# A selective state space stage on one core: scanning channel pairs in two passes, with the B rows sent by DMA and the expert gathers moved into the loop

## The chip, the core and the metric

The kernel runs on one core of a Trainium2 chip. It has five engines that run their own instruction streams and meet at semaphores: TensorE (PE), VectorE (DVE), ScalarE (ACT), GpSimd (POOL) and SyncE (SP, which here only issues DMAs). The metric is the device time of one launch in microseconds; lower is better. Only one of the kernel's six stages is edited, the state space stage.

## The reference, cut to what matters

4096 tokens (two sequences of 2048) of width 256 pass through a gated loop, a mixture of experts with two experts for each token, the state space layer, and a second mixture. What the edited stage computes for each token, in float32, is this:

```
x  = x + sum of the two expert rows of the token, each times its weight
h  = rmsnorm(layernorm(x)) * norm_weight
xc, z = h @ in_proj.T                     # 512 channels each
xc = silu(causal convolution of xc over 4 tokens)
dt, Bm, Cm = xc @ x_proj.T                # 16, 16 and 16 numbers per token
dt = softplus(dt @ dt_proj.T + bias)
for each of 16 states n and each channel:
    H[n] = exp(dt * A[n]) * H[n] + dt * xc * Bm[n]      # along the tokens
y  = sum over n of H[n] * Cm[n], + D * xc, * silu(z)
x  = x + y @ out_proj.T
```

## The kernel before, in words

Channels lie on partitions: 512 channels are CI = 4 groups of 128. Tokens lie along the free dimension, in NB = 8 blocks of BT = 512, four blocks to a sequence; at blocks 0 and 4 the recurrence starts from zero. The stage has a prologue and a loop over the blocks. In both, the order of each engine's work is that of the Python loops written for it; nothing is scheduled, and every engine goes through its list in order.

**The loop.** Block b has N = 16 steps, one for each state n. A step makes for all four channel groups:

- ScalarE, `decays`: four exponentials into `DA` (two buffers);
- TensorE, `spread`: a bfloat16 matmul with a selection matrix `SEL` that lays row n of B on all 128 partitions, into the PSUM tile `bB`. The row was split into three bfloat16 parts by VectorE before (`split_bc`);
- VectorE, `half_step`, twice: the product dt * xc * B for two channel groups into the PSUM tile `DBU` (line 1602), then a scan along the tokens for each of the two (line 1609) into a state buffer `H` (ring of 4, four groups each);
- GpSimd: keeps the last token's state (`c_h`, line 1280) and multiplies `H` by row n of C (line 1283). The C rows go through DRAM and come back on all partitions by DMA, four rows at a time;
- TensorE, `add_up`, two steps behind: adds the product up in PSUM `y` by matmuls with the identity.

**Work for the next and the last block** is spread over the same steps. While block b is scanned, `normalise`, `turn`, `x_part`, `convolve`, `x_proj` and `dt_proj` make block b+1 ready; `low_part` and `step_size` (GpSimd, after steps 10 to 13) finish its softplus, `z_part` and `copy_z` make the gate of block b, and `add_skip`, `gate`, `out_part`, `add_out` complete block b-1. All projections share one PSUM bank `Q`.

**The prologue.** GpSimd gathers the expert rows of all eight blocks by indirect DMA (line 1241), eight transfers for a block. VectorE adds them to `X` (`add_experts`, lines 1537 and 1542), computes row statistics of blocks 0 and 1, and after the last gather of blocks 2 to 7 in one go. Only then stands the first `half_step` in its list.

Of the kernel before, what the change touches and what calls it, by code (L numbers as in the profile page):

```python
# [1139 lines left out]
def state_space(nc, g, X, r, ident):  # L1140
    DI = 2 * D
    CI = DI // P
    N = 16
    TAPS = 4
    RING = 4
    GROUP = 4
    GROUPS = N // GROUP
    with ExitStack() as stack:
        m_ = Memory(nc, stack, "ss")
        WI, WO = m_.sb("wi", [P, KD, 2 * DI]), m_.sb("wo", [P, CI, D])  # L1150
        WX, WT = m_.sb("wx", [P, CI, P]), m_.sb("wt", [N, DI])
# [3 lines left out]
        SEL = m_.sb("sel", [P, N], BF16)  # L1155
# [3 lines left out]
        REST = HN[:].rearrange("p (a t) d -> p a (t d)", a=2)  # L1159
        XR = m_.sb("xr", [P, CI, TAPS - 1 + BT])  # L1160
        two = lambda name, shape, dt=F32: [m_.sb(f"{name}{b}", shape, dt) for b in range(2)]

        HT, XC, DT, DTX, BC = two("ht", [P, KD, BT]), two("xc", [P, CI, BT]), two("dt", [P, CI, BT]), two("dtx", [P, CI, BT]), two("bc", [P, BT], BF16)
        ZS, LN1 = m_.sb("zs", [P, CI, BT]), m_.sb("ln1", [P, CI, BT])
        DA, CS = two("da", [P, CI, BT]), two("cs", [P, GROUP, BT])
        H = [m_.sb(f"h{b}", [P, CI, BT]) for b in range(RING)]
        Y = [[H[2 * h + k][:, 0:2].rearrange("p a (t d) -> p (a t) d", d=D) for k in range(2)] for h in range(2)]
        SL = [m_.sb(f"sl{h}", [P, TPB * r.K], I32) for h in range(2)]
        ROWS, BC2 = m_.sb("rows", [64, BT]), m_.sb("bc2", [P, BT], BF16)
        c_h = m_.sb("c_h", [P, N, CI])  # L1170
        c_rows = nc.dram_tensor("ss_c_rows", (NB, N, BT), F32).ap()
        y, DBU, bB = m_.ps("y", [P, CI, BT]), m_.ps("dbu", [P, 2, BT]), m_.ps("bB", [P, BT])
        Q = m_.ps("q", [P, BT])
        s = {n: m_.sem(n) for n in (
            "loaded", "sel_steps", "decay_done", "pre", "stats_ready", "steps", "h_done", "t_raw", "ht_done", "x_raw", "x_done",
            "z_raw", "z_done", "conv_done", "xc_done", "zs_done", "xp_raw", "bc1_done", "bc_done", "dt_raw", "u_done", "exp_done",
            "ln_done", "tail", "dt_done", "dtx_done", "spread", "da_done", "dbu_done", "scanned", "pr_done", "summed", "c_stored",
            "skip_done", "yz_done", "out_raw", "out_done", "copied", "half_added", "carried", "xr_done")}
        fetched, added, c_loaded = ([m_.sem(f"{n}{h}") for h in range(2)] for n in ("fetched", "added", "c_loaded"))
        starts_at = lambda b: b % SB == 0  # L1180

# [5 lines left out]
        with nc.Block() as block:  # L1187

            @block.sync
            def _(sp):  # L1190
# [31 lines left out]
            def _(pool):  # L1222
                pool.memset(SEL[:], 0.0).then_inc(s["sel_steps"], 1)  # L1223
                for part in range(1, 4):
                    pool.wait_ge(s["sel_steps"], part)
                    pool.affine_select(out=SEL[:], in_=SEL[:], compare_op=ALU.not_equal, fill=1.0, base=-32 * part,
                                       pattern=[[-1, N]], channel_multiplier=1).then_inc(s["sel_steps"], 1)
                for h in range(2):
                    pool.sem_inc(added[h], TPB)
                with pool.Fori(0, NB // 2) as i:  # L1230
                    for h in range(2):

                        pool.wait_ge(added[h], i * TPB + TPB)
                        pool.tensor_copy(SL[h][:], r.slot[:, bass.ds((i * 2 + h) * TPB, TPB), :].rearrange("p t k -> p (t k)"))\
                            .then_inc(s["copied"], 1)
                        pool.wait_ge(s["copied"], 1)
                        pool.sem_clear(s["copied"])
                        for j in range(TPB):
                            for k in range(r.K):
                                n = j * r.K + k  # L1240
                                pool.indirect_dma_start(Y[h][k][:, j], None, r.ys,
                                                        bass.IndirectOffsetOnAxis(ap=SL[h][:, n:n + 1], axis=0)).then_inc(fetched[h], 16)

                PER = 6

                def low_part(b, half):
                    ch = Chain(pool, s["tail"], b * PER + half * 3)
                    part = slice(2 * half, 2 * half + 2)
                    e, u = DTX[b % 2][:, part], DT[b % 2][:, part]
                    wait(pool, "exp_done", b + 1)  # L1250
                    ch.link(pool.tensor_scalar(REST, e, 1.0, 1.0, ALU.add, ALU.subtract))
                    ch.link(pool.tensor_tensor(REST, e, REST, ALU.subtract))
                    ch.link(pool.tensor_tensor(u, u, REST, ALU.add))
# [15 lines left out]
                for half in range(2):  # L1269
                    low_part(0, half)  # L1270
                for half in range(2):
                    step_size(0, half)
                for b in range(NB):
                    prep, tail = b < NB - 1, b > 0
                    for n in range(N):
                        q = b * GROUPS + n // GROUP
                        wait(pool, "scanned", (b * N + n + 1) * 2)
                        h = H[n % RING]
                        if prep and not starts_at(b + 1):
                            pool.tensor_copy(c_h[:, n, :], h[:, :, BT - 1]).then_inc(s["carried"], 1)  # L1280
                            wait(pool, "carried", (b - b // SB) * N + n + 1)
# [432 lines left out]
```

## Time and profile before

| | |
|---|---|
| median of 3 runs | 3592.16 us (3588.15 to 3596.85) |
| profiled execution | 3591.36 us |
| its span on the core | 3589.6 us |
| mean granted TensorE clock | 0.846 |
| busy in the span | PE 2618.9, DVE 2105.9, POOL 1234.1, ACT 1044.9 us |
| state space stage | about 1657 to 2949 us of the span |

The profile is one execution. A timeline row tells when an instruction (or a run of equal ones, x2) starts on its engine, how long it is busy and, in brackets, how long the engine stood idle ahead of it and what released it. The stage's own loop begins with the first row of line 1602 and ends with the last of line 1609. In the stretch 2000 to 2200 us VectorE is busy 184.36 of 200 us, TensorE 153.93, GpSimd 146.67 and ScalarE 99.54.

### The profile page before, as it was taken

The page shows a single profiled execution, that of the slowest core. Times are in us where ns is not written, and L with a number is a line of the kernel's source. Part 1 is how long each engine was busy: PE and PEld are TensorE (multiplying, and loading weights), DVE is VectorE, ACT ScalarE, POOL GpSimd, SP SyncE. Part 2 cuts the span into 40 slices and gives each one's busy share as a digit, 9 for nine tenths or more (in the row PEclk, how much of TensorE's full clock was granted, in tenths as well). Part 3 has the DMA queues.
Part 4 walks back from the last instruction along what each step waited for, and adds up shares of the span by engine and source line. Part 5 has one row for each costly group of instructions (what it writes and reads, how often), then busy time and mean ns, then how long its engine had stood idle before and what let it go on. Part 6 is the DMA issues. An engine that isn't in the chain of part 4 may idle for free. (4 is left out here: it accounts for less than half of the span.)

```text
span 3589.6 us, 38815 instructions
## 1 busy us (share of the span) xinstructions
PE 2618.9 (73%) x11942; PEld 1793.3 (50%) x11942; DVE 2105.9 (59%) x3889; ACT 1044.9 (29%) x1613; POOL 1234.1 (34%) x689
## 2 busy tenths in 40 slices
PE   5655299761599999994266777767778668956993
PEld 2222166561499999994022332333323325636993
DVE  8999778364121112213698998998989963231221
ACT  4444122100111111111345545455455322101110
POOL 1222144305100000003658678687686740021003
PEclk8767699955799999997578988888889888978996
DMA  4110100001699999995200000000101000007995
GB/s 161 64 64 32 40 12 18 12 1 66 215 333 330 332 331 332 332 334 175 71 24 24 36 24 36 24 35 24 36 24 36 35 18 0 0 31 258 330 332 173
DMA packets 299023, 426.74 MB, mean 119 GB/s; under 512 B 23728, under 2 KB 197168, under 8 KB 294848
## 3 DMA queue, kind: packets, MB, share of 16 engines
q1 hardware_dynamic: 264384, 377.58, 31.4%
q0 software_dynamic: 9216, 25.18, 2.2%
q10 hardware_dynamic: 25344, 23.08, 1.9%
q8 instruction: 31, 0.51, 0.1%
q14 instruction: 48, 0.39, 0.0%
HBM read 362.58 MB, written 63.18 MB: 119 GB/s over the span
## 5 line engine op out<-in xcount | busy, mean ns | idle before, releaser
L1283 POOL TENSOR_TENSOR ss_h<-ss_h,ss_cs 128x2048 f32<-128x2048 f32 x128 | 579.0, 4525 | 89.7 <-DVE ss_h L1609 81.7
L1353 PE MATMUL ss_y<-ss_h,all_ident 128*128 128x512 f32 x1024 | 534.0, 671 | 27.9 <-POOL ss_h L1283 27.8
L1068 DVE TENSOR_TENSOR experts_in<-experts_sil,experts_pU 128x512 f32<-128x512 f32 x176 | 121.1, 688 | 665.4 <-PE experts_pU L1005 665.4
L1609 DVE TENSOR_TENSOR_SCAN ss_h<-ss_da,ss_c_h,ss_dbu 128x512 f32<-128x512 f32 x384 | 470.7, 1268 | 46.6 <-ACT ss_da L1479 40.7
L1353 PEld LDWEIGHTS ss_y<-ss_h,all_ident 128*128 128x128 f32 x1024 | 222.1, 220 | 314.7 <-issue 278.4
L1479 ACT ACTIVATE ss_da<-ss_dt,ss_decay 128x512 f32<-128x512 f32 x512 | 326.5, 711 | 178.2 <-POOL ss_dt L1259 90.7
L1005 PE MATMUL experts_pG<-experts_xt,experts_wg 128*128 128x128 f32 x2816 | 346.6, 277 | 0.0
L1005 PE MATMUL experts_pU<-experts_xt,experts_wu 128*128 128x128 f32 x2816 | 344.4, 276 | 0.0
L1014 PE MATMUL experts_pY<-experts_wd,experts_in 128*128 128x256 f32 x1408 | 332.7, 379 | 0.0
L1005 PEld LDWEIGHTS experts_pG<-experts_xt,experts_wg 128*128 128x128 f32 x2816 | 331.8, 193 | 0.1
L1602 DVE TENSOR_TENSOR ss_dbu<-ss_dtx,ss_bB 128x1024 f32<-128x1024 f32 x256 | 314.4, 1228 | 28.9 <-PE ss_bB L1345 1.2
L1005 PEld LDWEIGHTS experts_pU<-experts_xt,experts_wu 128*128 128x128 f32 x2816 | 330.0, 193 | 0.0
L1031 ACT ACTIVATE experts_xt<-experts_pT 128x256 f32<-128x256 f32 x176 | 67.6, 384 | 733.8 <-PE experts_pT L995 730.4
L1345 PE MATMUL ss_bB<-ss_bc,ss_sel 128*128 128x512 bf16 x128 | 55.5, 434 | 301.8 <-DVE ss_dbu L1602 301.5
L1014 PEld LDWEIGHTS experts_pY<-experts_wd,experts_in 128*128 128x128 f32 x1408 | 254.2, 190 | 27.3
L1223 POOL MEMSET ss_sel<- 128x16 bf16 x1 | 0.1, 112 | 732.6 <-POOLq L109 732.6
L218 PE MATMUL gl_bank<-gl_xt,gl_w 128*128 128x512 f32 x384 | 201.9, 690 | 37.7 <-DVE gl_neg L313 26.4
L1345 PEld LDWEIGHTS ss_bB<-ss_bc,ss_sel 128*128 128x128 bf16 x128 | 12.6, 98 | 391.0 <-issue 391.0
L995 PE MATMUL experts_pT<-all_ident,experts_xr 128*128 128x128 f32 x352 | 69.0, 278 | 177.4 <-DMA experts_xr<-moe_xs 177.3
L1044 ACT ACTIVATE experts_sil<-experts_pG 128x512 f32<-128x512 f32 x176 | 105.1, 597 | 257.3 <-PE experts_pG L1005 257.3
L1300 PE MATMUL ss_q<-ss_ht,ss_wi 128*128 128x512 f32 x256 | 167.8, 791 | 16.4 <-issue 8.5
L1061 DVE TENSOR_SCALAR experts_y<-experts_pY 128x256 f32<-128x256 f32 x176 | 74.8, 425 | 177.6 <-PE experts_pY L1014 177.6
(298 smaller groups left out, 3886.4 us busy)
## 6 DMA issues: line engine op xcount, KB each, us to landing
experts_wg<-in_w SPq DMA_DIRECT2D x128, 512.0 KB, 4.3
experts_wu<-in_w SPq DMA_DIRECT2D x128, 512.0 KB, 5.6
experts_wd<-in_wo SPq DMA_DIRECT2D x128, 512.0 KB, 6.7
ss_cs<-ss_c_rows SPq DMA_DIRECT2D x32, 1024.0 KB, 4.6
experts_wg<-in_gate_up SPq DMA_DIRECT2D x48, 512.0 KB, 4.7
experts_wu<-in_gate_up SPq DMA_DIRECT2D x48, 512.0 KB, 5.9
experts_wd<-in_down SPq DMA_DIRECT2D x48, 512.0 KB, 7.1
experts_xr<-moe_xs SPq DMA_DIRECT2D x176, 128.0 KB, 3.8
```

The lines of the kernel that those rows point to most:

```text
L218: mm = pe.matmul(bank[n % RING][:], W[:, k, f * D + c * P:f * D + (c + 1) * P], XT[:, k], start=(k == 0), stop=(k == KD - 1))
L1005: mm = pe.matmul(out[t.two][:, f * P:(f + 1) * P], w[t.b][:, k, f * P:(f + 1) * P], XT[t.two][:, k], start=(k == 0), stop=(k == KD - 1))
L1014: mm = pe.matmul(pY[t.two][:, 0:D], IN[t.two][:, f], WD[t.b][:, f], start=(f == 0), stop=(f == FS - 1))
L1044: nc.scalar.activation(SIL[t.two][:].rearrange("p f t -> p (f t)"), pG[t.two][:], ACT.Silu)\
L1061: nc.vector.tensor_scalar(Y[t.b][:], pY[t.two][:, 0:D], 1.0, None, ALU.mult).then_inc(s["y_done"], 1)
L1068: nc.vector.tensor_tensor(IN[t.two][:].rearrange("p f t -> p (f t)"), SIL[t.two][:], pU[t.two][:], ALU.mult)\
L1283: pool.tensor_tensor(h[:], h[:], CS[q % 2][:, n % GROUP].unsqueeze(1).to_broadcast([P, CI, BT]), ALU.mult)\
L1300: mm = pe.matmul(out, w[:, k, col:col + P], rhs[:, k], start=(k == 0), stop=(k == chunks - 1))
L1353: mm = pe.matmul(y[:, c], ident[:], H[n % RING][:, c], start=(n == 0), stop=(n == N - 1))
L1479: ins = A_(DA[n % 2][:, c], DT[b % 2][:, c], ACT.Exp, scale=DECAY[:, c, n:n + 1])
L1602: V.tensor_tensor(DBU[:], DTX[b % 2][:, part], bB[:].unsqueeze(1).to_broadcast([P, 2, BT]), ALU.mult)\
L1609: ins = V.tensor_tensor_scan(H[n % RING][:, c], DA[n % 2][:, c], DBU[:, c % 2], first, ALU.mult, ALU.add)
```

## The change

A block now goes through its 16 states twice, once for channel groups 0 and 1, then for groups 2 and 3: 32 steps k of half the width. `scan(b, k)` on VectorE is what one `half_step` was. Of the rest:

- `H` is a ring of 6 half-size buffers, `DA` of 3, `y` half as large; `Q` is two banks, given out in turn by a table of rounds (`AT_PE`).
- B rows: `SEL`, `spread` and `split_bc` are gone. B and C rows are stored to DRAM together; each pair of rows is read back by two broadcast DMAs (`BS`, ring of 2, and `CS`, ring of 3), in each pass again, and ScalarE copies a B row into one of two PSUM tiles `bB` for each step (`copy_b`).
- `low_part` loses its first GpSimd instruction, which two ScalarE activations replace (`exponential`, `rounded`). For block 0 the tail is on VectorE (`first_steps`).
- Prologue: only blocks 0 and 1 are gathered, added and given statistics. Blocks 2 to 7 follow in the loop of blocks 0, 2 and 4: gathers after GpSimd's steps 7, 9, 16 and 18, `add_experts(b + 2)` after scan 14, `add_experts(b + 3)` after scan 23, `row_stats(b + 2, 2)` after scan 27.

```diff
-    RING = 4
-    GROUP = 4
+    RING, DECAYS, BANKS = 6, 3, 2
+    GROUP = 2
+    B_RING, C_RING = 2, 3
...
+                for b in range(NB):                              # GpSimd
+                    prep, tail, fetch = b < NB - 1, b > 0, b in (0, 2, 4)
+                    for k in range(STEPS):
+                        times_c(b, k)
+                        if tail and k == 4:
+                            gate(b - 1)
+                        if fetch and k in (7, 9):
+                            gather(b + 2, range(k - 7, k - 5))
+                        if fetch and k in (16, 18):
+                            gather(b + 3, range(k - 16, k - 14))
+                        if prep and k in (23, 24):
+                            low_part(b + 1, k - 23)
+                        if prep and k in (25, 26):
+                            step_size(b + 1, k - 25)
...
+                    for k in range(STEPS):                       # TensorE
+                        if b * STEPS + k >= LAG:
+                            add_up(b * STEPS + k - LAG)
...
+                        if prep and k in (3, 5, 7, 9):
+                            x_part(b + 1, (k - 3) // 2)
+                        if tail and k in (7, 9):
+                            out_part(b - 1, (k - 7) // 2)
+                        if prep and 15 <= k < 15 + CI:
+                            dt_proj(b + 1, k - 15)
+                        if 26 <= k < 26 + CI:
+                            z_part(b, k - 26)
...
+                def copy_b(b, k):                                # ScalarE
+                    step = b * STEPS + k
+                    q = step // GROUP
+                    act.wait_ge(b_loaded[q % B_RING], 16 * (q // B_RING + 1))
+                    wait(act, "dbu_done", step - 1)
+                    A_(bB[step % 2][:], BS[q % B_RING][:, step % GROUP], ACT.Copy).then_inc(s["b_copied"], 1)
...
+                            copy_b(b, k + 1)
+                            decays(b, k + 1)
...
+                        if prep and 16 <= k < 16 + CI:
+                            copy_dt(b + 1, k - 16)
+                        if prep and k == 20:
+                            exponential(b + 1)
+                        if prep and k == 21:
+                            logarithm(b + 1)
+                        if prep and k == 22:
+                            rounded(b + 1)
+                        if 27 <= k < 27 + CI:
+                            copy_z(b, k - 27)
+                        if k == 31:
+                            silu_z(b)
...
+                    for k in range(STEPS):                       # VectorE
+                        scan(b, k)
+                        if tail and k == 2:
+                            add_skip(b - 1, 1)
+                        if k == N + 2:
+                            add_skip(b, 0)
+                        if prep and k in (5, 7, 9, 11):
+                            convolve(b + 1, (k - 5) // 2)
+                        if tail and k in (8, 10):
+                            add_out(b - 1, (k - 8) // 2)
+                        if fetch and k == 14:
+                            add_experts(b + 2)
+                        if fetch and k == 23:
+                            add_experts(b + 3)
+                        if fetch and k == 27:
+                            row_stats(b + 2, 2)
```

On ScalarE, the end of block 0 before (`ss_zs` is the gate's z, `ss_da` the decays, `ss_q` the projection bank):

```order
L1479 ACTIVATE ss_da0<-ss_dt0,ss_decay 128x512 [waits ss_scanned,ss_dt_done]
L1479 ACTIVATE ss_da0<-ss_dt0,ss_decay 128x512 x3
L1469 ACTIVATE ss_zs<-ss_q 128x512 [waits ss_z_raw] x2
L1479 ACTIVATE ss_da1<-ss_dt0,ss_decay 128x512 [waits ss_scanned,ss_dt_done]
L1479 ACTIVATE ss_da1<-ss_dt0,ss_decay 128x512 x3
L1473 ACT_TABLE_LOAD
```

and now, from `copy_z(0, 2)` to the gate's silu at the block's last step:

```order
L1476 ACTIVATE ss_zs<-ss_q0 128x512 [waits ss_z_raw,ss_tail]
L1495 ACTIVATE ss_bB1<-ss_bs1 128x512 [waits ss_dbu_done,ss_b_loaded1]
L1487 ACTIVATE ss_da1<-ss_dt0,ss_decay 128x512 [waits ss_scanned,ss_dt_done]
L1487 ACTIVATE ss_da1<-ss_dt0,ss_decay 128x512
L1476 ACTIVATE ss_zs<-ss_q1 128x512 [waits ss_z_raw,ss_tail]
L1495 ACTIVATE ss_bB0<-ss_bs0 128x512 [waits ss_dbu_done,ss_b_loaded0]
L1487 ACTIVATE ss_da2<-ss_dt1,ss_decay 128x512 [waits ss_scanned,ss_dt_done]
L1487 ACTIVATE ss_da2<-ss_dt1,ss_decay 128x512
L1480 ACT_TABLE_LOAD
L1480 ACTIVATE ss_zs<-ss_zs 128x2048 [waits ss_z_done]
```

A copy of z, which waits for TensorE and for GpSimd's `low_part` ("ss_tail"), now stands between the B copies of following scans.

On GpSimd, around `low_part` of block 1 before:

```order
L1283 TENSOR_TENSOR ss_h2<-ss_h2,ss_cs0 128x2048 [waits ss_c_loaded0,ss_carried]
L1251 TENSOR_SCALAR ss_hn<-ss_dtx1 128x1024 [waits ss_exp_done]
L1252 TENSOR_TENSOR ss_hn<-ss_dtx1,ss_hn 128x1024 [waits ss_tail]
L1253 TENSOR_TENSOR ss_dt1<-ss_dt1,ss_hn 128x1024 [waits ss_tail]
L1280 COPY ss_c_h<-ss_h3 128x4 [waits ss_scanned,ss_tail]
```

and now, after steps 24 and 25:

```order
L1295 TENSOR_TENSOR ss_h<-ss_h,ss_cs0 128x1024 [waits ss_c_loaded0,ss_carried]
L1267 TENSOR_TENSOR ss_zs<-ss_dtx1,ss_zs 128x1024 [waits ss_rest_done]
L1269 TENSOR_TENSOR ss_dt1<-ss_dt1,ss_zs 128x1024 [waits ss_tail]
L1292 COPY ss_c_h<-ss_h 128x2 [waits ss_scanned]
L1295 TENSOR_TENSOR ss_h<-ss_h,ss_cs0 128x1024 [waits ss_c_loaded0,ss_carried]
L1276 TENSOR_TENSOR ss_dt1<-ss_dt1,ss_xr 128x1024 [waits ss_tail,ss_ln_done]
```

Each pair of full-width softplus instructions now follows a step of half the width.

## Rows read from the trace of the kernel before

**Rows 1.** Waits of VectorE in the loop: engine, tile, line, releaser, us in total, times, longest.

```profile
DVE ss_h L1609 <- ACT ss_da L1479: 51.6, 30, 6.3
```

**Rows 2.** Timeline: start us, us, engine, line, operation, tiles, count; first, middle, last scans.

```profile
1795.43 1.23 DVE L1602 TENSOR_TENSOR ss_dbu<-ss_dtx,ss_bB 128x1024 f32<-128x1024 f32 x1
...
2052.30 1.23 DVE L1602 TENSOR_TENSOR ss_dbu<-ss_dtx,ss_bB 128x1024 f32<-128x1024 f32 x1
...
2056.15 1.23 DVE L1602 TENSOR_TENSOR ss_dbu<-ss_dtx,ss_bB 128x1024 f32<-128x1024 f32 x1
...
2921.52 2.45 DVE L1609 TENSOR_TENSOR_SCAN ss_h<-ss_da,ss_c_h,ss_dbu 128x512 f32<-128x512 f32 x2
```

**Rows 3.** Timeline of the prologue, all engines; idle before and releaser in brackets.

```profile
1659.63 1.02 POOL L1241 DMA_INDIRECT ss_h<-moe_ys,ss_sl  x1 [0.90 <-POOL ss_sl L1234]
...
1671.31 1.67 DVE L1537 SCALAR_TENSOR_TENSOR all_x<-ss_h,moe_weight,all_x 128x256 f32<-128x256 f32 x4 [2.79 <-DMA ss_h<-moe_ys,ss_sl]
...
1685.69 2.71 DVE L76 BATCH_NORM_STATS2 ss_stats<-all_x 128x6 f32<-128x256 f32 x8
...
1697.05 2.08 ACT L1430 ACTIVATE ss_hn<-all_x,ss_shift,ss_rstd 128x256 f32<-128x256 f32 x4 [28.86 <-DVE ss_shift L1560]
...
1703.03 3.78 PE L1300 MATMUL ss_q<-ss_ht,ss_wi 128*128 128x512 f32 x4 [0.78 <-issue]
...
1710.65 3.78 PE L1300 MATMUL ss_q<-ss_ht,ss_wi 128*128 128x512 f32 x4 [3.84 <-DVE ss_xc L1570]
...
1751.33 2.07 PE L1340 MATMUL ss_q<-ss_rows,ss_wt 16*128 16x512 f32 x2 [1.36 <-issue]
```

**Rows 4.** Timeline before the first scan, VectorE beside GpSimd.

```profile
1764.72 5.83 DVE L1542 SCALAR_TENSOR_TENSOR all_x<-ss_h,moe_weight,all_x 128x256 f32<-128x256 f32 x4
...
1767.88 2.40 POOL L1253 TENSOR_TENSOR ss_dt<-ss_dt,ss_hn 128x1024 f32<-128x1024 f32 x1
...
1770.66 7.94 DVE L76 BATCH_NORM_STATS2 ss_stats<-all_x 128x6 f32<-128x256 f32 x24
...
1781.43 2.34 POOL L1261 TENSOR_TENSOR ss_dtx<-ss_dt,ss_xc 128x1024 f32<-128x1024 f32 x1
...
1781.50 2.30 DVE L62 TENSOR_SCALAR ss_tmp<-ss_mv 128x24 int32<-128x24 int32 x1
```

**Rows 5.** Timeline of GpSimd inside the loop.

```profile
2054.12 2.38 POOL L1252 TENSOR_TENSOR ss_hn<-ss_dtx,ss_hn 128x1024 f32<-128x1024 f32 x1
...
2056.58 2.35 POOL L1253 TENSOR_TENSOR ss_dt<-ss_dt,ss_hn 128x1024 f32<-128x1024 f32 x1
...
2058.99 0.19 POOL L1280 COPY ss_c_h<-ss_h 128x4 f32<-128x4 f32 x1
```

**Rows 6.** Timeline of ScalarE inside the loop.

```profile
2054.11 0.60 ACT L1469 ACTIVATE ss_zs<-ss_q 128x512 f32<-128x512 f32 x1 [4.36 <-PE ss_q L1300]
...
2057.17 1.28 ACT L1473 ACT_TABLE_LOAD   x1
...
2058.46 1.91 ACT L1473 ACTIVATE ss_zs<-ss_zs 128x2048 f32<-128x2048 f32 x1
...
2899.53 1.32 ACT L1479 ACTIVATE ss_da<-ss_dt,ss_decay 128x512 f32<-128x512 f32 x2
```

**Rows 7.** Timeline of TensorE inside the loop.

```profile
2073.29 5.40 PE L1353 MATMUL ss_y<-ss_h,all_ident 128*128 128x512 f32 x8 [3.70 <-POOL ss_h L1283]
...
2140.32 3.62 PE L1368 MATMUL ss_q<-ss_wo,ss_dtx 128*128 128x256 f32 x16
```

**Rows 8.** Groups by line and shape: busy us, mean ns, idle before, releasers.

```profile
L1570 DVE SCALAR_TENSOR_TENSOR ss_q<-ss_xr,ss_conv_w,ss_q 128x512 f32<-128x512 f32 x64 | 47.8, 746 | 17.8 <-ACT ss_q L1440 10.6 <-issue 6.1
...
L1581 DVE TENSOR_SCALAR ss_bc<-ss_q 128x512 bf16<-128x512 f32 x8 | 5.5, 692 | 0.3
```

**Rows 9.** DMA issues of the loop: count, KB each, median us to landing.

```profile
ss_cs<-ss_c_rows SPq DMA_DIRECT2D x30, 1024.0 KB, 4.6
```

**Rows 10.** Timeline of VectorE at the end of the stage.

```profile
2948.02 0.69 DVE L1594 TENSOR_TENSOR all_x<-all_x,ss_q 128x512 f32<-128x512 f32 x1 [3.81 <-PE ss_q L1368]
```

More of the change, by code:

```diff
@@ L1166, in state_space @@
[L1166 to L1169, printed above, removed]
+        LN1 = XR[:, :, TAPS - 1:]
+        ring = lambda name, shape, n=2: [m_.sb(f"{name}{b}", shape) for b in range(n)]
+        HT, XC, DT, DTX = ring("ht", [P, KD, BT]), ring("xc", [P, CI, BT]), ring("dt", [P, CI, BT]), ring("dtx", [P, CI, BT])
@@ L1182, in wait, with rounds_at @@
+        def rounds_at(b, k):
+            return [(kind, b + d, i) for kind, d, i in AT_PE.get(k, ()) if 0 <= b + d < NB]
+        rounds = first_block + [q for b in range(NB) for k in range(STEPS) for q in rounds_at(b, k)] + [("out", NB - 1, 0), ("out", NB - 1, 1)]
+        number = {q: n for n, q in enumerate(rounds)}
+        bank = lambda kind, b, i=0: Q[number[kind, b, i] % BANKS]
         def wait(engine, name, value):
@@ L1230, in _ @@
[L1230 to L1242, printed above, removed]
@@ L1244, in _, with gather @@
-                PER = 6
+                def gather(b, tiles):
+                    if b > 1:
+                        wait(pool, "added", TPB * b)
+                    for j in tiles:
+                        for k in range(r.K):
+                            t = b * TPB + j
+                            pool.indirect_dma_start(Y[buffer_of(b)][:, j, k], None, r.ys,
+                                                    bass.IndirectOffsetOnAxis(ap=r.slot[:, t, k:k + 1], axis=0))\
+                                .then_inc(fetched[buffer_of(b)], 16)
@@ L1246, in low_part @@
                 def low_part(b, half):
-                    ch = Chain(pool, s["tail"], b * PER + half * 3)
                     part = slice(2 * half, 2 * half + 2)
[L1249 to L1253, printed above, removed]
+                    wait(pool, "rest_done", b + 1)
@@ L1295, in _, with acquire, project @@
                 pe.wait_ge(s["loaded"], LOADED)
-                pe.wait_ge(s["sel_steps"], 4)
-                def project(out, w, col, rhs, chunks):
+                def acquire(kind, b, i=0):
+                    n = number[kind, b, i]
+                    if n >= BANKS:
+                        before, b0, i0 = rounds[n - BANKS]
+                        name, per = FREES[before]
+                        wait(pe, name, b0 * per + i0 + 1)
+                    return bank(kind, b, i)
+                def project(out, w, col, rhs, chunks, m=P):
@@ L1365, in out_part, with z_part @@
+                    out = acquire("dt", b, c)
+                    pe.matmul(out[:], WT[:, c * P:(c + 1) * P], ROWS[0:N, :], start=True, stop=True).then_inc(s["dt_raw"], 1)
+                def z_part(b, c):
+                    out = acquire("z", b, c)
+                    project(out[:], WI, DI + c * P, HT[b % 2], KD).then_inc(s["z_raw"], 1)
+                def out_part(b, half):
+                    wait(pe, "yz_done", b * CI + CI)
+                    out = acquire("out", b, half)
                     for j in range(2):
@@ L1414, in _ @@
+                for n in range(LAG, 0, -1):
+                    add_up(NB * STEPS - n)
                 out_part(NB - 1, 0)
@@ L1553, in row_stats @@
+                def row_stats(b, count):
+                    a, e = b * TPB, (b + count) * TPB
+                    wait(dve, "added", e)
+                    v, d, q, t = var[:, a:e], rstd[:, a:e], rms[:, a:e], tmp[:, a:e]
+                    norm_stats(nc, pre, lambda j: X[:, a + j], stats[:, a:e], mv[:, a:e], d, t, 1e-5, var=v)
                     pre.link(V.tensor_tensor(v, v, d, ALU.mult))
```

449 lines of the change are left out of this document (199 added, 250 removed).

## The prediction, as made before the changed kernel ran

> **What bounds the kernel now.** I looked first at who waits for whom in the state space stage, then at VectorE's timeline, since there it is the engine that hardly ever stands. The loop runs from the first product at 1795.4 us to the end of the last scan at 2921.5 + 2.45 = 2924.0 us: 1128.5 us [rows 2]. VectorE waits in it 51.6 us for decays [rows 1]; all other time it works. Its unit is one product of 1.23 us and two scans of 2.45 us, one unit each 3.85 us [rows 2], and there are 8 x 32 = 256 of them. TensorE, GpSimd and ScalarE have slack in the mean; they matter where they make VectorE late. The reader is to see that whatever is put into VectorE's list in the loop is paid in full, and what leaves the prologue is gained in full.
>
> **The change part by part.** The number of 3.85 us units is the same; two passes alone change nothing on VectorE.
>
> *The prologue.* Gathers are issued one per 1.25 us from 1659.6 on, and the first block's rows are added from 1671.3, about 2 us behind its last issue [rows 3]. Without the selection matrix and the slot copy the first issue comes some 2 us earlier, so the adding starts at about 1669.1. Adding is two groups of 1.67 us, 3.3 us. The statistics of 8 tiles took from 1685.7 to 1697.0 = 11.3 us, of which the first pass over the tiles 2.71 us; for 4 tiles I take 9.7 us. So `normalise(0)` starts at 1682.1 and not at 1697.0. Then the input projection: with one bank each channel group took 1710.65 - 1703.03 = 7.6 us, of which TensorE 3.8 [rows 3]; with two banks the groups follow at about 3.85 us, so 3 x 3.8 = 11.4 us less (less 1.5 for `add_experts(1)` between them). x_proj is unchanged; the split of B, C ahead of `dt_proj` goes (4 x 0.69 = 2.8 us [rows 8], and one copy, 0.6), and dt_proj goes at TensorE's 2.07 us and not at 3.4: 4 us. By that the exponential ends at about 1728.7. Now come Identity 1.91, table load 1.28, logarithm 1.91, Identity 1.91 [rows 6] = 7.0, then `first_steps`, 8 instructions of 1024 elements, 1.23 us each as the product of that size: 10 us. First product at 1745.8: **49.6 us earlier**. The 25 us of statistics of the other 24 tiles, which stood on VectorE's path, are gone from here.
>
> *VectorE's list in the loop.* Off: seven splits, 7 x 2.77 = 19.4 us [rows 8], and the last half of an `add_skip` that moves behind the end, 1.3 us. The old waits for decays go too, 51.6 us [rows 1], since their causes move; new waits are counted apart. On: six `add_experts`, 6 x 3.3 = 19.6, and three statistics of 8 tiles, 3 x 11.3 = 33.9 us [rows 3].
>
> *Sharing with GpSimd.* In the prologue before, the four additions of line 1542 took 5.83 us beside GpSimd's two-input instructions, against 1.67 for four alone [rows 3, 4]; a tiny line 62 lasted from 1781.50 to 1783.80, exactly until GpSimd's instruction of 1781.43 ended; the statistics' first pass ran at 7.94/24 us each, undisturbed [rows 4]. So VectorE gets in about one such instruction for each of GpSimd's, 2.35 us. The Trainium skill ("SBUF — State Buffer", the glossary's shared port pair) says that the two engines arbitrate for one pair of ports, that the lock is held for a whole instruction and the loser fully blocks; by this rule, the trace agrees. It speaks against this change, as three jobs on that pair move from a quiet prologue to beside a GpSimd that works nearly all the time; without it the sum below would be 49 us less. Product and scan read PSUM for one operand and run beside GpSimd at their usual time [rows 2].
> `add_experts(b + 2)` after scan 14 meets one multiplication by C: +2.2 us. `add_experts(b + 3)` after scan 23 meets it and `low_part`, three instructions: +6. The statistics after scan 27 meet GpSimd's arrears (below) for 10 us, in which some 7 of 37 small steps pass: +8.2. Together 16.4 a fetching block, **49 us**.
>
> *GpSimd's arrears.* A step costs it 0.27 + 2.4 = 2.67 us, a `low_part` or `step_size` half 4.87 [rows 5], VectorE a step 3.85. From the end of scan 23 (t = 0) GpSimd ends: step 23 at 2.7, low 7.5, 24 at 10.2, low 15.1, 25 at 17.8, size 22.5, 26 at 25.2, size 29.9, 27 at 32.6; scan 27 ended at 15.4. The ring of 6 just holds. But z_part(3) stands on TensorE behind `add_up` of step 27 (1.8 to 3.6 us; eight matmuls took 5.40 after an idle of 3.7, as many columns 3.62 without it [rows 7]), then 1.9 us itself; copy_z(3) on ScalarE stands behind z_part(3), and behind copy_z(3) the B copy for the next block's scan 0. That copy ends at 32.6 + 3.6 + 1.9 + 0.6 + 0.6 = 39.4, where VectorE wants it at 30.8: product 1.23 and scans, end 43.2 against 34.7, 8.6 us late. Behind it come silu_z and two table loads, 1.28 + 1.91 + 1.28 [rows 6], ahead of the next decays, another 2.7. So **11.3 us** in each of blocks 1, 3, 5, 6: 45.2. In fetching blocks the statistics cover it, block 7 has no `low_part`.
>
> *ScalarE at steps 19 to 23.* From scan 18's end: `add_skip` 1.3, the waiting `add_up` 3.6, dt_proj(3) 1.0, copies of dt 1.4 = 7.3; B copy and decays 0.6 + 1.3; exponential and Identity 3.8; 0.6 + 1.3; table and logarithm 3.2; B copy 0.6: 18.9. VectorE would want this B copy at 16.7; the decays after a table load follow at 21.5, scan 23 ends at 24.0 and not at 20.6. **3.4 us** in 7 blocks: 23.8.
>
> *The output projection.* out_part(0) shares its bank with x_part(1), so starts after convolve(1), 2.2 us [rows 8] after scan 7; 3.6 to 5.4 us [rows 7] against 3.85 of scan 8: 0.7. out_part(1) stands behind x_part(3), which waits for convolve(2): 3.3 + 3.6 + 0.2 after it, against 3.85: 3.4. Together **4.1 us** in 6 blocks: 24.6.
>
> *The B and C rows.* Not in the trace before is a transfer of 512 KB; one of 1024 KB landed in 4.6 us [rows 9], and half of it should not take longer. A pair of B rows is asked for when the copies of the pair two before are done, some 4 steps (15 us) ahead of its use, also where the C load ahead of it in SyncE's queue waits for GpSimd. So I take nothing, and less than nothing it can't be, as no wait is named for the rows of C now; the other end is 128 pairs late by 1 us each, 128 us, which only landings of over 15 us bring. The B copies themselves (0.6 us beside 1.3 us of decays [rows 6], in a step of 3.85) lie beside VectorE's work.
>
> *The gathers.* In blocks 0, 2 and 4 GpSimd issues four times four of them, 5 us each time [rows 3]. It loses 5 us and gains 3.85 - 2.67 = 1.2 us a step, so it is level again by steps 14 and 23, and the ring of 6 covers a lag of two steps: nothing.
>
> *The end.* After the last scan 24.7 us passed [rows 2, 10]. Now half-size steps: 2.7 + 2.7, two skips 1.4, gates 1.6, out_part 5.4, 3.6 in the other bank at once, 0.7: 18.0. **6.7 us** less.
>
> **The sum.** Loop: 1128.5 - 51.6 - 19.4 - 1.3 + 19.6 + 33.9 + (49.2 + 45.2 + 23.8 + 24.6 = 142.8) = 1252.5, 124.0 more. Total 3591.4 - 49.6 + 124.0 - 6.7 = 3659 us. The profiled 3591.4 stands 0.8 us below the median, so this needs no correction.
>
> **The rivals.**
> (a) GpSimd is not in arrears: the place is step 27's multiplication, and the point from which it decides is whether it ends within about 6 us of scan 27 and not 17. Then z is never late (-45.2), the statistics run free (-24.6), the second add_experts meets one instruction and not three (-11.4): 3659 - 81 = 3578 us, faster. For it: GpSimd loses a 3.6 us instruction of each half of `low_part`. Against: the remaining ones are measured at 2.4 us, and 4 x (2.67 + 4.87) doesn't fit in 4 x 3.85.
> (b) No mutual exclusion worth the name in the loop, as GpSimd's gaps let VectorE in: 3659 - 49 = 3610 us. Against it are five rows of the prologue.
> (c) TensorE falls to the low clock between steps: its duty falls to 1.8 of 3.85 us. Then add_up and z_part take twice the time: +3.7 at the boundary, +3.6 for the outputs, in 6 blocks +43: 3702 us. For it: 5.40 after a short idle; against: the self-correction, as slow matmuls leave no idle time.
> (d) The opposite, every chain at the high clock: -1.8 x 4, -1.9 x 7, -2.4 x 6 = -35: 3624 us, which I count as the low side of the forecast.
>
> **How the numbers follow.** Forecast 0.72, with 3620 to 3690 of its own; (a) 0.13; (b) 0.05; (c) 0.10. A change of under 0.2%, 7 us, can hardly be told from none in this kernel. Faster is (a) where it comes in full: 0.13; same 0.05, slips of (a) and of the forecast's low side; slower the rest, 0.82. The range goes from just above (a)'s time to (c): 3582 to 3704.
>
> **What would show it.** The first product near 1746 us of the span; statistics in the loop of about 19 us, with single small instructions of 2.3 us; VectorE waiting for ScalarE at the start of blocks 2, 4, 6 and 7 by some 11 us, with ScalarE's z copies waiting for TensorE and that for GpSimd; waits for TensorE at the second `add_out`. The forecast is wrong if VectorE's idle time in the loop is under 50 us, or if the small instructions keep 0.2 us there.

## The result, and the profile after

The changed kernel takes 3632.56 us (median of 4 runs, 3631.59 to 3636.11), the kernel before 3590.15 us beside it: a ratio of 1.0119, 95% interval 1.0100 to 1.0138, so 1.2% slower. The forecast was 3659 us, in a range of 3582 to 3704. The profiled execution took 3636.1 us, 3.5 above that median; its span is 3634.4 us, 44.8 more than before, at nearly the same mean granted clock (0.847).

First the bounds of the prologue's last part, of the loop and of the stage, from VectorE's timeline (columns as in [rows 2]).

```profile
1728.70 1.22 DVE L1594 TENSOR_TENSOR ss_zs<-ss_dtx,ss_zs 128x1024 f32<-128x1024 f32 x1 [15.90 <-ACT ss_zs L1470]
...
1738.54 1.22 DVE L1620 TENSOR_TENSOR ss_dbu<-ss_dtx,ss_bB 128x1024 f32<-128x1024 f32 x1
```
```profile
2975.25 2.45 DVE L1627 TENSOR_TENSOR_SCAN ss_h<-ss_da,ss_c_h,ss_dbu 128x512 f32<-128x512 f32 x2
...
2994.46 0.69 DVE L1612 TENSOR_TENSOR all_x<-all_x,ss_q 128x512 f32<-128x512 f32 x1 [2.77 <-PE ss_q L1367]
```

The stage began at 1654.8 us (before: 1657.1). The first product stands at 1738.5 instead of 1795.4 [rows 2], so the prologue takes 83.8 us and not 138.3; 16 us of that VectorE waits for `rounded(0)`, whose release starts `first_steps`. The loop now ends at 2977.7 and takes 1239.2 us, against 1128.5; the end of the stage takes 17.5 us and not 24.7. Before and behind the stage 4.0 us less passed. -54.6 + 110.7 - 7.3 - 4.0 = +44.8.

So the loop is what lost. VectorE's waits in it:

```profile
engine line waited for: us in total, times, longest us
DVE ss_dbu L1620 <- ACT ss_bB L1495: 46.8, 28, 4.4
DVE all_x L1612 <- PE ss_q L1367: 25.6, 13, 3.8
DVE ss_h L1627 <- ACT ss_da L1487: 15.6, 11, 1.4
```

Before it waited 54.4 us: 51.6 for decays [rows 1], which the prediction took for all, and 2.8 for three other things, 1.2 of them for the B row that then came from TensorE. Now it waits 88.9 us (these three and two more of 0.5 and 0.4), most of it for a B copy (`ss_bB`) that ScalarE made late, and 25.6 us for the output projection. No wait of ScalarE or GpSimd in the loop is put down to a load of B or C rows. By place VectorE's waits are three. This is the end of block 1, all engines:

```profile
2044.44 2.34 POOL L1295 TENSOR_TENSOR ss_h<-ss_h,ss_cs 128x1024 f32<-128x1024 f32 x1
...
2046.42 1.23 DVE L1620 TENSOR_TENSOR ss_dbu<-ss_dtx,ss_bB 128x1024 f32<-128x1024 f32 x1 [4.19 <-ACT ss_bB L1495]
...
2046.83 0.30 PEld L1376 LDWEIGHTS ss_y<-ss_h,all_ident 128*128 128x128 f32 x2 [2.78 <-POOL ss_h L1295]
...
2048.65 1.88 PE L1332 MATMUL ss_q<-ss_ht,ss_wi 128*128 128x512 f32 x4
...
2050.65 0.60 ACT L1476 ACTIVATE ss_zs<-ss_q 128x512 f32<-128x512 f32 x1 [3.07 <-PE ss_q L1332]
...
2051.15 0.60 ACT L1495 ACTIVATE ss_bB<-ss_bs 128x512 f32<-128x512 f32 x1
...
2051.83 1.23 DVE L1620 TENSOR_TENSOR ss_dbu<-ss_dtx,ss_bB 128x1024 f32<-128x1024 f32 x1 [1.70 <-ACT ss_bB L1495]
```

The row of 2044.44 is GpSimd's multiplication of step 27, while VectorE is already waiting to begin scan 31. It ends at 2046.8, and then one row releases the next: `add_up`, z_part(3), copy_z(3) at 2050.65, the B copy at 2051.15, VectorE's product at 2051.83 after 1.70 us of idle time. The 4.19 us at 2046.42, ahead of scan 31, are the same chain with copy_z(2). Behind silu_z and its two table loads VectorE waits 1.24 and 1.42 us more. So block 1's end costs 8.55 us, and the four places of this kind (after blocks 1, 3, 5 and 6) cost 32.7 us.

The second place is scans 22 and 23 (in blocks 0 and 4 scan 21 too), first ScalarE, then VectorE:

```profile
1997.90 0.69 ACT L1453 ACTIVATE ss_dtx<-ss_q,ss_dt_b 128x512 f32<-128x512 f32 x1 [6.88 <-PE ss_q L1355]
...
2000.80 1.90 ACT L1458 ACTIVATE ss_dtx<-ss_dtx 128x2048 f32<-128x2048 f32 x1
...
2007.70 1.91 ACT L1466 ACTIVATE ss_xr<-ss_dtx 128x2048 f32<-128x2048 f32 x1
2009.51 0.58 ACT L1495 ACTIVATE ss_bB<-ss_bs 128x512 f32<-128x512 f32 x1
```
```profile
2005.22 1.23 DVE L1620 TENSOR_TENSOR ss_dbu<-ss_dtx,ss_bB 128x1024 f32<-128x1024 f32 x1 [1.05 <-ACT ss_bB L1495]
...
2010.18 1.23 DVE L1620 TENSOR_TENSOR ss_dbu<-ss_dtx,ss_bB 128x1024 f32<-128x1024 f32 x1 [1.25 <-ACT ss_bB L1495]
2012.83 2.45 DVE L1627 TENSOR_TENSOR_SCAN ss_h<-ss_da,ss_c_h,ss_dbu 128x512 f32<-128x512 f32 x2 [1.41 <-ACT ss_da L1487]
```

ScalarE stands 6.88 us for dt_proj(3), then has the exponential, an Identity and the logarithm (the first starts at 2000.80, the last at 2007.70), with the B copies between them: VectorE waits 1.05 + 1.25 + 1.41. Over seven blocks this place costs 29.7 us.

The third is the output projection of the second half, TensorE and then VectorE:

```profile
1951.16 2.60 PE L1332 MATMUL ss_q<-ss_ht,ss_wi 128*128 128x512 f32 x4 [3.29 <-DVE ss_xc L1584]
1953.55 4.71 PE L1367 MATMUL ss_q<-ss_wo,ss_dtx 128*128 128x256 f32 x16
```
```profile
1958.29 0.69 DVE L1612 TENSOR_TENSOR all_x<-all_x,ss_q 128x512 f32<-128x512 f32 x1 [3.66 <-PE ss_q L1367]
```

`x_part` (line 1332) starts when the convolution (line 1584) has freed a bank, the output projection (line 1367) stands behind it, and VectorE, one scan later, waits 3.66 us for that.

What VectorE does beside GpSimd shows in durations, not in waits. After scan 23 and scan 27 of block 0:

```profile
1846.65 5.84 DVE L1554 SCALAR_TENSOR_TENSOR all_x<-ss_y,moe_weight,all_x 128x256 f32<-128x256 f32 x4
1852.41 3.75 DVE L1559 SCALAR_TENSOR_TENSOR all_x<-ss_y,moe_weight,all_x 128x256 f32<-128x256 f32 x4
...
1870.76 2.69 DVE L76 BATCH_NORM_STATS2 ss_stats<-all_x 128x6 f32<-128x256 f32 x8
...
1874.48 2.31 DVE L62 TENSOR_SCALAR ss_tmp<-ss_mv 128x8 int32<-128x8 int32 x1
1876.83 2.09 DVE L63 TENSOR_SCALAR ss_rstd<-ss_tmp 128x8 int32<-128x8 int32 x1
...
1889.62 0.17 DVE L1575 SCALAR_TENSOR_TENSOR ss_shift<-ss_mv,ss_rstd 128x8 f32<-128x8 f32 x1
```

Eight additions take 9.5 us, of which 3.3 are their own [rows 3]; the statistics take 19.0 us, with single instructions of 8 columns at 2.31 and 2.09 us, as line 62 in [rows 4]. The additions after scan 14 take 5.3 us. All loop work of this kind takes 1239.2 - 88.9 - 1053.7 = 96.6 us, where 1053.7 is VectorE's loop without it (measured in e8_all_front below). Taken directly, from the end of the scan ahead of each job to the start of the product behind it, they are 33.4 us in each of blocks 0, 2 and 4 or 100.2 together. I take the difference of 3.6 us to be bookkeeping: the idle time of a row holds the ordinary gap ahead of an instruction too, and this loop has more waits than that of e8_all_front.

### The profile page after: what moved, and what is told of

Same layout as the page of the kernel before. It is cut to its first block and busy times, and to the rows that moved or that the text cites. A ratio compares the mean times of both kernels' runs of the same rounds, so it can differ in the third digit from the quotient of the medians.

```text
span 3634.4 us, 39811 instructions
## 1 busy us (share of the span) xinstructions
PE 2603.9 (72%) x11814; PEld 1764.0 (49%) x11814; DVE 2147.4 (59%) x3979; ACT 1203.8 (33%) x1870; POOL 1189.7 (33%) x878
## 5 line engine op out<-in xcount | busy, mean ns | idle before, releaser
L1376 PE MATMUL ss_y<-ss_h,all_ident 128*128 128x512 f32 x1024 | 591.1, 717 | 381.1 <-POOL ss_h L1295 288.6
L1295 POOL TENSOR_TENSOR ss_h<-ss_h,ss_cs 128x1024 f32<-128x1024 f32 x256 | 602.4, 2354 | 114.0 <-DVE ss_h L1627 98.5
L1376 PEld LDWEIGHTS ss_y<-ss_h,all_ident 128*128 128x128 f32 x1024 | 210.8, 221 | 727.3 <-POOL ss_h L1295 420.3
L1627 DVE TENSOR_TENSOR_SCAN ss_h<-ss_da,ss_c_h,ss_dbu 128x512 f32<-128x512 f32 x384 | 470.7, 1268 | 17.9 <-ACT ss_da L1487 11.3
L1620 DVE TENSOR_TENSOR ss_dbu<-ss_dtx,ss_bB 128x1024 f32<-128x1024 f32 x256 | 314.1, 1227 | 68.6 <-ACT ss_bB L1495 46.8
L1487 ACT ACTIVATE ss_da<-ss_dt,ss_decay 128x512 f32<-128x512 f32 x512 | 338.1, 708 | 2.3 <-DVE ss_dt L1599 2.0
L1495 ACT ACTIVATE ss_bB<-ss_bs 128x512 f32<-128x512 f32 x256 | 152.2, 594 | 298.2 <-DVE ss_dbu L1620 298.2
L1332 PE MATMUL ss_q<-ss_ht,ss_wi 128*128 128x512 f32 x256 | 139.1, 672 | 25.6 <-DVE ss_xc L1584 24.8
L218 PEld LDWEIGHTS gl_bank<-gl_xt,gl_w 128*128 128x128 f32 x384 | 83.3, 222 | 150.9 <-issue 116.4
```

The lines of the kernel that those rows point to most:

```text
L218: mm = pe.matmul(bank[n % RING][:], W[:, k, f * D + c * P:f * D + (c + 1) * P], XT[:, k], start=(k == 0), stop=(k == KD - 1))
L1295: pool.tensor_tensor(h, h, CS[q % C_RING][:, step % GROUP].unsqueeze(1).to_broadcast([P, 2, BT]), ALU.mult)\
L1332: mm = pe.matmul(out, w[:, k, col:col + m], rhs[:, k], start=(k == 0), stop=(k == chunks - 1))
L1376: mm = pe.matmul(y[:, c], ident[:], H[step % RING][:, c], start=(n == 0), stop=(n == N - 1))
L1487: ins = A_(DA[step % DECAYS][:, c], DT[b % 2][:, 2 * pair + c], ACT.Exp, scale=DECAY[:, 2 * pair + c, n:n + 1])
L1495: A_(bB[step % 2][:], BS[q % B_RING][:, step % GROUP], ACT.Copy).then_inc(s["b_copied"], 1)
```

## The experiments

All start from the changed kernel (3632.6 us). Each was timed 4 to 12 times beside the kernel before; a ratio is to that kernel, with its 95% interval. A line `...` in a diff stands for lines left out.

**e1_step_late: GpSimd's second softplus half apart from the first.**

```diff
-                        if prep and k in (25, 26):
-                            step_size(b + 1, k - 25)
+                        if prep and k in (27, 31):
+                            step_size(b + 1, (k - 27) // 4)
```

> step_size moved from GpSimd's steps 25, 26 to 27, 31. The changed kernel stands at 3632.6 us. Theory (GpSimd's arrears after four jobs in a row hold the z copies on ScalarE, and through them the B copies): the multiplication of step 27 ends 9.5 us earlier, the waits at the start of blocks 2, 4, 6 and 7 fall from 31.3 us together to the 11 us that silu_z's table loads make, and in fetching blocks the statistics meet some two instructions of GpSimd less (-4.7 us three times): 3632.6 - 20 - 14 = 3598 us. Rival (the B copies are late because ScalarE has one job more in each step, whatever GpSimd does): the same waits remain, 3625 to 3635 us.

Measured: 3593.4 us, ratio 1.0013 (1.0004 to 1.0022), 39 us less by a move of four GpSimd instructions. VectorE's idle rows from scan 21 of block 1 to scan 2 of block 2 are now

```profile
1996.07 1.23 DVE L1620 TENSOR_TENSOR ss_dbu<-ss_dtx,ss_bB 128x1024 f32<-128x1024 f32 x1 [0.36 <-ACT ss_bB L1495]
...
2001.54 1.23 DVE L1620 TENSOR_TENSOR ss_dbu<-ss_dtx,ss_bB 128x1024 f32<-128x1024 f32 x1 [1.76 <-ACT ss_bB L1495]
...
2006.51 1.23 DVE L1620 TENSOR_TENSOR ss_dbu<-ss_dtx,ss_bB 128x1024 f32<-128x1024 f32 x1 [1.25 <-ACT ss_bB L1495]
2009.16 2.45 DVE L1627 TENSOR_TENSOR_SCAN ss_h<-ss_da,ss_c_h,ss_dbu 128x512 f32<-128x512 f32 x2 [1.42 <-ACT ss_da L1487]
...
2048.42 2.45 DVE L1627 TENSOR_TENSOR_SCAN ss_h<-ss_da,ss_c_h,ss_dbu 128x512 f32<-128x512 f32 x2 [0.80 <-PE ss_y L1376]
```

The first four belong to scans 21 to 23 and are left; at the block's start only 0.80 us for the ring of state buffers remains. The four places that had 32.7 us keep 2.2. The expectation left 11 us there for silu_z's table loads: they went too, so without the delay by GpSimd ScalarE's lead covers them. The statistics took 4.0 us less, three times. For the block starts the rival, a ScalarE with too much to do, is out; the waits at scans 21 to 23, which this move doesn't touch, are e4's matter.

**e2_front: gathers, additions and statistics back in the prologue.**

```diff
-        buffer_of = lambda b: 1 if b == 1 else 0
-        uses_of = lambda b: 1 if b < 2 else b
+        buffer_of = lambda b: b % 2
+        uses_of = lambda b: b // 2 + 1
...
+                for b in range(2, NB):
+                    add_experts(b)
+                row_stats(2, NB - 2)
                 first_steps()
```

The lines left out issue all gathers in GpSimd's prologue and take gathers, additions and statistics out of the loop.

> All gathers, additions and statistics back in the prologue, two buffers in turn; the loop is otherwise that of the changed kernel. Theory (work put into the loop costs its own time plus 16 us of blocking by GpSimd in each fetching block, and the prologue gets dearer by the gathers only): loop -3 x (17.8 + 16.1) = -101.8, but blocks 0, 2, 4 then show the boundary wait that the statistics covered, +8.5 x 3 = +25; first product from 1738.5 to about 1772, +33: 3632.6 - 44 = 3589 us. Rival (VectorE and GpSimd don't block each other to speak of in the loop, the extra is elsewhere): loop -53 + 25, prologue +33: 3638 us.

Measured: 3616.2 us, 1.0083 (1.0070 to 1.0097): between the two. The loop went from 1239.2 to 1165.9 us (1793.6 to 2959.5), 73.3 less where 76.8 were worked out, and block 0's end has the late B copy that the statistics had covered:

```profile
1929.10 1.23 DVE L1621 TENSOR_TENSOR ss_dbu<-ss_dtx,ss_bB 128x1024 f32<-128x1024 f32 x1 [6.18 <-ACT ss_bB L1496]
```

What was mis-sized is the prologue: the first product stands 55 us later and not 33 (as the stage began 2.4 us earlier, the prologue itself is 57.4 us longer). Its statistics of 24 tiles begin only after the last gather and stand ahead of `first_steps`:

```profile
1766.22 7.94 DVE L76 BATCH_NORM_STATS2 ss_stats<-all_x 128x6 f32<-128x256 f32 x24
...
1793.61 1.22 DVE L1621 TENSOR_TENSOR ss_dbu<-ss_dtx,ss_bB 128x1024 f32<-128x1024 f32 x1
```

**e3_out_later: the output projection at steps 11 and 12, add_out at 13 and 14.**

```diff
-                        if tail and k in (7, 9):
-                            out_part(b - 1, (k - 7) // 2)
+                        if tail and k in (11, 12):
+                            out_part(b - 1, k - 11)
-                        if tail and k in (8, 10):
-                            add_out(b - 1, (k - 8) // 2)
+                        if tail and k in (13, 14):
+                            add_out(b - 1, k - 13)
```

> out_part moved from TensorE's steps 7 and 9 to 11 and 12, add_out from 8 and 10 to 13 and 14; banks follow. Theory (the output projection starts behind a convolution whose bank it gets, with one scan of cover): VectorE's waits for TensorE at add_out, 25.5 us in the loop, nearly all go, perhaps 3 us come back at x_proj: 3632.6 - 22 = 3610 us. Rival (TensorE is simply slow there, at the low clock, and needs the same time elsewhere): 3625 to 3635 us.

Measured: 3612.1 us, 1.0065 (1.0053 to 1.0077). The waits for TensorE at line 1612 are two, 8.5 us, and both lie behind the last scan. The loop is 25.2 us shorter; in the profile 3.3 of that went into a longer prologue. The other waits are nearly unchanged:

```profile
DVE ss_dbu L1620 <- ACT ss_bB L1495: 48.0, 28, 5.1
...
DVE all_x L1612 <- PE ss_q L1367: 8.5, 2, 5.7
```

**e4_dt_early: dt_proj(3) at step 17, ahead of the waiting add_up.**

```diff
-                 18: [("dt", 1, 3)], 26: [("z", 0, 0)], ...
+                 17: [("dt", 1, 2), ("dt", 1, 3)], 26: [("z", 0, 0)], ...
-                        if prep and k == 20:
+                        if prep and k == 19:
                             exponential(b + 1)
+                        if prep and k == 20:
+                            plus_one(b + 1)
```

The lines left out move `dt_proj` and `copy_dt` accordingly and split the Identity (`plus_one`) from the exponential.

> dt_proj(3) goes before the add_up that waits for add_skip, copy_dt(3) one step earlier, the exponential at step 19 with its Identity at step 20. Theory (dt_proj(3) stands behind the waiting add_up, and exponential, Identity and logarithm in a row eat ScalarE's lead): the waits of 3.7 to 5.2 us at scans 22 and 23 go in 7 blocks, 29 us together: 3632.6 - 26 = 3607 us. Rival (ScalarE is short of time in steps 18 to 23 whatever the order): 3620 to 3635 us.

Measured: 3609.1 us, 1.0058 (1.0046 to 1.0070). The waits for ScalarE fell from 46.8 + 15.6 to 27.1 + 5.7 us, those at scans 21 to 23 are gone and the block starts are as before:

```profile
DVE ss_dbu L1628 <- ACT ss_bB L1498: 27.1, 12, 4.2
DVE ss_h L1635 <- ACT ss_da L1490: 5.7, 4, 1.4
```

**e5_add22: the second addition ahead of low_part.**

```diff
-                        if fetch and k == 23:
+                        if fetch and k == 22:
                             add_experts(b + 3)
```

> add_experts(b + 3) after scan 22 and not 23, so ahead of GpSimd's low_part. Theory (an addition waits once for each two-input instruction that GpSimd has in its queue): that job meets one such instruction and not three, -4.1 us three times, and covers ScalarE's late B copy, -3 us three times; but the statistics after scan 27 then begin with GpSimd 17 us behind and not 13, +3.5 us three times: 3632.6 - 10 = 3622 us, with the job at 5.4 us in the trace and not 9.5, and the statistics at 22 us and not 19. Rival (the additions are slow for another reason, such as late gathers): the job stays at 9.5 us, time 3628 to 3636 us.

Measured: 3624.1 us, 1.0089 (1.0075 to 1.0104). In block 0:

```profile
1842.00 3.74 DVE L1554 SCALAR_TENSOR_TENSOR all_x<-ss_y,moe_weight,all_x 128x256 f32<-128x256 f32 x4
1845.67 1.66 DVE L1559 SCALAR_TENSOR_TENSOR all_x<-ss_y,moe_weight,all_x 128x256 f32<-128x256 f32 x4
...
1865.66 2.69 DVE L76 BATCH_NORM_STATS2 ss_stats<-all_x 128x6 f32<-128x256 f32 x8
...
1887.77 1.23 DVE L1620 TENSOR_TENSOR ss_dbu<-ss_dtx,ss_bB 128x1024 f32<-128x1024 f32 x1
```

The eight additions take 5.3 us and not 9.5; the statistics, in front of a GpSimd further behind, 22.1 and not 19.0. The cost goes by what GpSimd has in its queue. That is against the rival, by which the job would have stayed at 9.5 us.

**e6_more_dma: half as much DMA traffic again.**

```diff
+                    sp.dma_start(EXTRA[:].rearrange("p n t -> p (n t)"),
+                                 bc_rows[b, row:row + GROUP].rearrange("n t -> (n t)").partition_broadcast(P))\
+                        .then_inc(s["extra"], 16)
```

A wait left out here holds each of these DMAs until the one before it has landed.

> For each pair of rows a third broadcast DMA of 512 KB is issued into a buffer that nothing reads, half as much traffic again in the loop. Theory (B and C rows come well ahead of their use, so the DMA route costs nothing): the same within 3 us of the changed kernel, 3630 to 3636 us. Rival (the added DMA traffic, to SBUF or in SyncE's queue, is part of what the changed kernel lost): slower in proportion, by 10 us or more, 3643 us and up.

Measured: 3633.8 us, 1.0117 (1.0100 to 1.0134), and VectorE's waits are the same to 0.1 us. The loop moves 204 MB and not 138, which is against the rival; that the two streams of the changed kernel cost nothing follows from this and from the missing waits for them, not from a run without them:

```profile
ss_bs<-ss_bc_rows SPq DMA_DIRECT2D x125, 512.0 KB, 3.6
ss_extra<-ss_bc_rows SPq DMA_DIRECT2D x125, 512.0 KB, 4.9
ss_cs<-ss_bc_rows SPq DMA_DIRECT2D x125, 512.0 KB, 3.7
```

**e7_all and e8_all_front: the moves together.**

> The four moves together (step_size at 27 and 31, out_part at 11 and 12, dt_proj(3) before the waiting add_up, add_experts(b + 3) after scan 22), gathers in the loop. If the causes are separate, the savings add up: 3632.6 - 39.2 (measured) - 20.5 (measured) - 23.5 (measured) - 10 = 3539 us. If they share a cause (ScalarE's lead), each hides part of another: 3560 us or more.

> The first three moves, with all gathers, additions and statistics in the prologue as in e2_front. From its measured 3616.2: the waits at the block starts, 8 us in each of 7 blocks, go (-56), and as measured alone -20.5 and -23.5: 3516 us, faster than with the gathers in the loop, because 48 us of blocking are absent there and the prologue costs 55 more against 53.5 of own work. Rival (the prologue's 55 us outweigh it once the loop has no other waits): 3540 us or more, slower than e7_all.

The first holds the moves of e1, e3, e4 and e5; the second those of e1, e3 and e4 on top of e2. Measured: e7_all 3541.2 us, 0.9861 (0.9845 to 0.9878), e8_all_front 3511.9 us, 0.9777 (0.9763 to 0.9791). The times lie 2 and 4 us from the sums of the savings (3539 and 3516), where a shared cause would have left 3560 us or more: the causes are separate in the main. VectorE's waits in the loop of e8_all_front:

```profile
DVE ss_h L1636 <- ACT ss_da L1491: 3.7, 4, 1.4
DVE ss_h L1636 <- PE ss_y L1376: 1.8, 2, 1.4
DVE ss_dbu L1629 <- DVE ss_h L1636: 1.5, 3, 0.5
DVE ss_dbu L1629 <- ACT ss_bB L1499: 1.4, 3, 0.5
```

Its loop is 1793.1 to 2855.3 = 1062.1 us, with 8.4 us of waits: 1053.7 us of work. The kernel before had 1128.5 - 54.4 = 1074.1, of which the splits and the last `add_skip` (19.4 + 1.3) are gone: 1053.4. So the two passes of half width cost VectorE nothing. Against e7_all the prologue costs 53.9 us more and the loop 84.5 less.

**e9_front_idle: first_steps and half of the statistics into the prologue's waits.**

```diff
-                for b in range(2, NB):
+                for b in range(2, NB, 2):
                     add_experts(b)
-                row_stats(2, NB - 2)
-                first_steps()
+                    add_experts(b + 1)
+                    row_stats(b, 2)
+                    if b == 2:
+                        first_steps()
```

> As e8_all_front, with first_steps and the statistics of blocks 2 and 3, then of 4 and 5, put where VectorE waited for gathers in the prologue (7.2 to 11.4 us each time). Theory (the end of the prologue is the last gather's addition at about 1766, then what VectorE still has to do): after it stand only the statistics of two blocks, 11.3 us, and not 19 + 10: first product at 1777.5 and not 1793.1, 3511.9 - 15.6 = 3496 us. Rival (GpSimd's issuing is held up by these VectorE instructions with two SBUF operands, so the gathers come later): 3503 us or more.

Measured: 3503.8 us, 0.9765 (0.9747 to 0.9783), by profile 8.8 us earlier at the first product, not 15.6. The time is the rival's, its reason isn't: gathers in a row take 0.95 us as ever, but GpSimd stood 5.0 us until VectorE had freed a buffer, because `first_steps` and the statistics delayed the additions of block 4, and the first gather behind that wait took 3.72 us. So the last gather was issued 7.9 us later than in e8_all_front:

```profile
1745.54 3.72 POOL L1259 DMA_INDIRECT ss_y<-moe_ys,moe_slot  x1 [5.03 <-DVE all_x L1568]
1749.57 0.96 POOL L1259 DMA_INDIRECT ss_y<-moe_ys,moe_slot  x1 [0.30 <-issue]
```

This is the fastest version, 2.35% below the kernel before and 3.5% below the changed one. Against e8_all_front the intervals of the two ratios overlap; the 8 us rest on the times, which don't overlap (3502.1 to 3507.8 against 3509.6 to 3513.1), and on the two profiles.

## Why the prediction was right, step by step

It was right in direction and mechanism, and too high: 26 us in time (3659 against 3632.6), and 23 us in the difference of the two profiled executions, where 67.7 us were forecast and 44.8 came. The table is in terms of the latter; its differences add up to those 23 us.

| term | forecast | measured |
|---|---|---|
| prologue to first product | -49.6 | -54.6 |
| VectorE's own loop work without the moved jobs | 1056.2 | 1053.7 (e8) |
| the moved jobs, with blocking | 53.5 + 49.2 | 96.6 (100.2 by rows) |
| waits at block starts | 45.2 | 32.7 |
| waits at scans 21 to 23 | 23.8 | 29.7 |
| waits at add_out | 24.6 | 25.6 |
| other waits in the loop | 0 | 0.9 |
| B and C rows by DMA | 0 | 0 (no wait for them; e6) |
| end of the stage | -6.7 | -7.3 |
| outside the stage | 0 | -4.0 |

*What leaves the prologue is gained in full*: yes. The prologue became 54.6 us shorter, 5.0 more than worked out. Those 5.0 lie in the projections: from the start of `normalise(0)` to the end of the exponential 41.6 us passed (1680.0 to 1721.6), not 46.6. But the same work costs some 97 to 100 us in the loop; e8 against e7 shows both sides, 53.9 us of prologue against 84.5 of loop.

*VectorE's own loop work*: 2.5 us less than forecast, since 2.8 us of waits other than those for decays had been taken for work.

*Sharing with GpSimd*: the one-for-one passing read from [rows 4] held; 9.3, 5.5 and 19.5 us were worked out for the three jobs, and the trace has 9.5, 5.3 and 19.0.

*GpSimd's arrears* is the most mis-sized term: 11.3 us a block worked out, 8.2 measured on average and 8.55 in block 1. The chain was right link by link (e1 removes it). In block 1 GpSimd was at 31.5 and not 32.6 us at step 27, since line 1276 takes 2.18 us and not 2.35; and `add_up` took 1.98 us where 3.6 was taken from the 5.40 of [rows 7]. I had put every `add_up` after an idle stretch at the low clock; at 2046.83, after an idle of 1.71 us, it was at the high one. These two, 1.1 and 1.6 us, are the difference to 11.3 in that block.

*ScalarE at steps 19 to 23*: 3.4 us worked out, 3.7 to 5.3 measured in each block, the larger in blocks 0 and 4. That there the scans are shorter, 2.33 and not 2.45 us, and VectorE so comes earlier, fits, but wasn't tested.

*The rest*: 4.0 us of the difference lie outside the stage, where nothing was changed; why is open. *Luck*: two terms came out higher than forecast by 6.9 us together, waits of 0.9 us had no term, and the others came out lower by 30.7; had the errors all gone one way, the difference would have been 38 us off and not 23.

Rival (a), a GpSimd that is not in arrears, did not come of itself, but is what e1 made by hand in part: 81 us were priced for it and 39 came. The block starts had only 32.7 us to give and not 45.2; and as e1 leaves both low_part halves where they were, the second addition takes as long as it did and the statistics lose 4.0 us a time and not 8.2. Rival (b) is out by the durations and e5. Rival (c) is out as priced: from 1800 to 2900 us the granted clock is 0.84 (before: 0.86), and the chain at the block starts is shorter than forecast, not longer. Its own sum counts the boundary in six blocks where four have it; that would be 3695 and not 3702 us.

## What to carry to other kernels

Before a job is moved from a prologue into a loop, ask what runs beside it there. An addition with both operands in SBUF takes 0.4 us alone (1.67 for four) and took up to 2.6 us beside a GpSimd that multiplies nearly all the time, and the engine that pays was the one that had no slack. Next, follow each in-order list across engines. A late job for the next block (here a copy of z) reaches the critical engine through an unrelated instruction that is queued behind it. Moving four GpSimd instructions from behind steps 25 and 26 to behind steps 27 and 31 was worth 39 us.

## What the runs showed of the hardware that I had not expected

After idle times of nearly the same length TensorE ran at either clock. In the changed kernel four `add_up` matmuls took 3.61 us after an idle of 3.26 us (the granted clock from 1934 to 1939 us is 0.66), but 2.48 after 3.42 and 1.98 after 1.71 (from 2046 to 2049 it is 1.00). In the middle case the clock fell within the group: its weight loads take 0.19 us each up to 2040.69 and 0.33 us from 2041.15 on.

```profile
1935.06 3.61 PE L1376 MATMUL ss_y<-ss_h,all_ident 128*128 128x512 f32 x4 [3.26 <-POOL ss_h L1295]
```
```profile
2039.73 2.48 PE L1376 MATMUL ss_y<-ss_h,all_ident 128*128 128x512 f32 x4 [3.42 <-POOL ss_h L1295]
...
2046.83 1.98 PE L1376 MATMUL ss_y<-ss_h,all_ident 128*128 128x512 f32 x4 [1.71 <-POOL ss_h L1295]
```

The pair of 3.26 and 3.42 us shows that the idle time just ahead doesn't tell alone whether the matmuls run at 1.2 or 2.4 GHz; a forecast of such a chain should carry both durations. And a third broadcast stream raised the landing time of none of the other two (3.6 and 3.7 us without it and with it).

What held VectorE up were GpSimd's instructions with two inputs. In the prologue before, GpSimd's one-input instruction of line 1251 ran from 1761.44 to 1765.10 us, and four additions of line 1537 that started at 1763.13 beside it took their usual 1.67 us; the next four, which also met the two-input instructions of lines 1252 and 1253, took 5.83 [rows 4]. This was seen in one place only.
